# Query and key parts copied from SBUF to SBUF instead of through HBM, and row maxima turned by halves from batch 1 on

### Which function is being tuned?

```python
# x, ctx: (8, 256, 128) fp32; 16 heads of 8 columns; 8 experts, capacity 256
def attention(query, key, value):
    Q, K, V = heads(query @ Wq.T + bq), heads(key @ Wk.T + bk), heads(value @ Wv.T + bv)
    scores = einsum('bhqd,bhkd->bhqk', Q, K) / sqrt(8)
    return merge(einsum('bhqk,bhkd->bhqd', softmax(scores), V)) @ Wo.T + bo
x = x + tanh(g_xattn) * attention(layernorm(x), ctx, ctx)
# route: top-1 of 8 experts, tokens counted in order, those beyond the capacity dropped
x = x + tanh(g_ffn) * experts(layernorm(x))
```

### What does the change do?

The parts go from `parts` straight into `stack` by one DMA for each of the twelve products (six for queries, six for keys), so the scratch in HBM and both passes through it go. Within each group of 64 partitions a head's column d now has rows 8d to 8d+7: six parts and two rows of a `frame` (zeros on the query side, ones on the key side), which a DMA writes once for each stack; the last two rows of the group carry the maximum. The peaks read 62 rows instead of 48, the scores 64 instead of 50. The fronts of batches 1 and 2 move from before the first peaks to between them, some first fills go from VectorE to GpSimd, statistics and normalisation of later batches come one or two slots earlier, and only batch 0 handles maxima by quarters.

```diff
-HROWS = PARTS * HD
-SROWS = HROWS + 2
 GROUP = P // 2
+HROWS = GROUP - 2
+SROWS = GROUP
-BY_QUARTER = 3
+BY_QUARTER = 1
...
-    statistics1=-28, norm1=-28, turn_xn=-26, xnT=-26, project_qk=-25, qk=-25,
-    part0=-24, rest=-24, part1=-23, part2=-22, store0=-23, store1=-22, store2=-21, load_stack=-19,
+    statistics1=-30, norm1=-29, turn_xn=-26, xnT=-26, project_qk=-25, qk=-25,
+    part0=-24, rest=-24, part1=-23, part2=-22, place0=-23, place1=-22, place2=-21,
...
-NEARER = {1: 8, 3: 3}
-PLACED = {("store0", 1): -9, ("store1", 1): -8, ("store2", 1): -7, ("load_stack", 1): -6,
-          ("part0", 1): -9, ("rest", 1): -9, ("part1", 1): -8, ("part2", 1): -8,
-          ("part0", 2): -6, ("rest", 2): -5, ("part1", 2): -4, ("part2", 2): -3,
-          ("store0", 2): -3, ("store1", 2): -2, ("store2", 2): -1, ("load_stack", 2): 1}
-LATE = {3: -5, 4: -1, 5: 7, 6: 15, 7: 23}
+PLACED = {("project_qk", 1): -8, ("qk", 1): -8, ("part0", 1): -8, ("rest", 1): -8, ("part1", 1): -7, ("part2", 1): -7,
+          ("place0", 1): -7, ("place1", 1): -6, ("place2", 1): -5,
+          ("turn_xn", 2): -7, ("xnT", 2): -7, ("project_qk", 2): -6, ("qk", 2): -6,
+          ("part0", 2): -5, ("rest", 2): -5, ("part1", 2): -4, ("part2", 2): -4,
+          ("place0", 2): -4, ("place1", 2): -3, ("place2", 2): -2,
+          ("norm1", 3): -4, ("locate", 0): 17, ("kept", 0): 17}
+LATE = {3: -9, 4: -1, 5: 7, 6: 15, 7: 23}
...
+        q_places = ((0, 1, 2), (3, 4), (5,))
+        k_places = ((1, 3, 5), (2, 4), (0,))
+        def put(eng, batch, part, t, product):
+            eng.dma_start(stack[batch % STACKS][product::HD, t],
+                          parts[batch % 2][:, part, t, :]).then_inc(stack_in[batch % STACKS], DMA)
...
-            def store_part(batch, part):
-            def load_stack(batch):
+            def frame_stack(i):
+                for product in (PARTS, PARTS + 1):
+                    sp.dma_start(stack[i][product::HD], frame[:]).then_inc(framed[i], DMA)
+            def put_part(batch, part):
+                wait(sp, (part0_ready, part1_ready, part2_ready)[part], batch)
                 wait(sp, st_mm, batch - STACKS, UNITS, UNITS)
+                for product in q_places[part]:
+                    put(sp, batch, part, 0, product)
+                for product in k_places[part]:
+                    put(sp, batch, part, 1, product)
...
             for part in range(3):
-                store_first(part, 1)
-            for part in range(3):
-                store_first(part, 0)
-            load_first(1)
-            load_first(0)
+                put_first_keys(part)
+            for part in (1, 2):
+                put_first_queries(part)
+            frame_stack(1)
...
# GpSimd: order of the first work
             draw_first()
-            fill_ones(0)
+            fill_frame()
             first_root()
             draw_rest()
             roots(1)
             norm1(1)
             roots(2)
             norm1(2)
-            fill_ones(1)
...
+                if slot == -2:
+                    frame_last_values()
+                if slot == -1:
+                    zero_kept()
...
# ScalarE
             first_q()
+            wait(act, part0_ready, 0)
+            for product in q_places[0]:
+                put(act, 0, 0, 0, product)
             copy_xn(1)
-            copy_qk(1)
-            copy_xn(2)
-            copy_qk(2)
...
# VectorE
+            frame_values(0)
             first_statistics(0)
...
-            for i in range(3):
-                frame_values(i)
-            nc.vector.memset(kept[:], 0.0).then_inc(kept_zero, 1)
             gated_bias()
+            frame_values(1)
...
# TensorE
             turn_xn(1)
-            keep_busy(2)
-            project_qk(1)
-            keep_busy(2)
-            turn_xn(2)
-            keep_busy(2)
-            project_qk(2)
-            keep_busy(2)
+            keep_busy(4)
...
# host: rows of Wq, Wk, bq, bk
-        return rows.reshape(PAIRS, 2, HD, -1).transpose(2, 1, 0, 3).reshape(D, -1)
+        return rows.reshape(PAIRS, 2, HD, -1).transpose(1, 2, 0, 3).reshape(D, -1)
```

More of the change, by code:

```diff
@@ L60 @@
 TWO_ONES = 1.0019378662109375
-FRONT = ("statistics1", "norm1", "turn_xn", "xnT", "project_qk", "qk", "part0", "rest", "part1", "part2",
-         "store0", "store1", "store2", "load_stack")
-NEARER = {1: 8, 3: 3}
-PLACED = {("store0", 1): -9, ("store1", 1): -8, ("store2", 1): -7, ("load_stack", 1): -6,
[3 rows of a table removed]
-LATE = {3: -5, 4: -1, 5: 7, 6: 15, 7: 23}
+PLACED = {("project_qk", 1): -8, ("qk", 1): -8, ("part0", 1): -8, ("rest", 1): -8, ("part1", 1): -7, ("part2", 1): -7,
[5 more added lines that the diff above has]
+LATE = {3: -9, 4: -1, 5: 7, 6: 15, 7: 23}
 LATE_BIAS, LATE_WEIGHTS = 4, (10, 18)
@@ L78, in place @@
         return PLACED[work, batch]
-    return SLOTS * batch + AT[work] + (NEARER.get(batch, 0) if work in FRONT else 0)
+    return SLOTS * batch + AT[work]
 def due(slot, work):
@@ L104, in sem @@
             return es.enter_context(nc.semaphore(name))
-        qk_scr = [nc.dram_tensor(f"qk_scr{b}", (2, PARTS, HD, 2, PAIRS, SEQ), BF16, kind="Internal").ap()
-                  for b in range(NB)]
         mask_scr = [nc.dram_tensor(f"mask_scr{b}", (EXPERTS, SEQ), BF16, kind="Internal").ap() for b in range(NB)]
@@ L125, in build @@
         idle = sb("idle", [P, 512], BF16)
+        frame = sb("frame", [2 * HD, 2, PAIRS, SEQ], BF16)
         tg = sb("tg", [P, 2])
@@ L199, in build @@
         late_in = {b: sem(f"late_in{b}") for b in LATE}
-        idle_set, k0_mm, k0_ready, k0_split, k0_out = (
-            sem("idle_set"), sem("k0_mm"), sem("k0_ready"), sem("k0_split"), sem("k0_out"))
+        idle_set, k0_mm, k0_ready, k0_split = sem("idle_set"), sem("k0_mm"), sem("k0_ready"), sem("k0_split")
         wqk_in, wvo_in, we_in, pars_in, be_loaded = (
             sem("wqk_in"), sem("wvo_in"), sem("we_in"), sem("pars_in"), sem("be_loaded"))
-        parts_out = [sem("parts_out0"), sem("parts_out1")]
-        stack_in = [[sem(f"stack_in{i}_{half}") for half in range(2)] for i in range(STACKS)]
+        stack_in = [sem(f"stack_in{i}") for i in range(STACKS)]
+        frame_set, framed = sem("frame_set"), [sem(f"framed{i}") for i in range(STACKS)]
         max_in = [[sem(f"max_in{half}_{r}") for r in range(2)] for half in range(2)]
@@ L212, in build @@
         drawn, ident_ready, half_ready, const_ready = sem("drawn"), sem("ident_ready"), sem("half_ready"), sem("const_ready")
-        stack_ones, v_zero, v_ones, kept_zero = sem("stack_ones"), sem("v_zero"), sem("v_ones"), sem("kept_zero")
+        v_zero, v_ones, kept_zero = (
+            [sem(f"v_zero{i}") for i in range(3)], [sem(f"v_ones{i}") for i in range(3)], sem("kept_zero"))
         tg_ready, bias_mm, bias_ready, gbo_ready = sem("tg_ready"), sem("bias_mm"), sem("bias_ready"), sem("gbo_ready")
@@ L256, in wait @@
                 eng.wait_ge(s, count * unit)
-        def parts_landed(batch):
-            return (6 * (batch // 2 + 1) - (3 if batch % 2 == 0 else 0)) * DMA
         def stack_landed(batch):
-            return (2 * (batch // STACKS + 1) + (2 if batch % STACKS == 0 else 0)) * DMA
+            return 2 * PARTS * (batch // STACKS + 1) * DMA
+        q_places = ((0, 1, 2), (3, 4), (5,))
[3 more added lines that the diff above has]
+                          parts[batch % 2][:, part, t, :]).then_inc(stack_in[batch % STACKS], DMA)
         block = es.enter_context(nc.Block())
@@ L304, in load_stack @@
-            def load_stack(batch):
-                sp.wait_ge(parts_out[batch % 2], parts_landed(batch))
-                wait(sp, st_mm, batch - STACKS, UNITS, UNITS)
[L307 to L314, removed]
+            def frame_stack(i):
+                for product in (PARTS, PARTS + 1):
+                    sp.dma_start(stack[i][product::HD], frame[:]).then_inc(framed[i], DMA)
@@ new lines, in put_part, with put_first_keys @@
+            def put_part(batch, part):
+                wait(sp, (part0_ready, part1_ready, part2_ready)[part], batch)
+                wait(sp, st_mm, batch - STACKS, UNITS, UNITS)
+                for product in q_places[part]:
+                    put(sp, batch, part, 0, product)
+                for product in k_places[part]:
+                    put(sp, batch, part, 1, product)
+            def put_first_keys(part):
+                sp.wait_ge(k0_split, (1, 3, 4)[part])
+                for product in k_places[part]:
+                    put(sp, 0, part, 1, product)
@@ L316, in load_quarter, with put_first_queries @@
+            def put_first_queries(part):
+                sp.wait_ge((part0_ready, part1_ready, part2_ready)[part], 1)
+                for product in q_places[part]:
+                    put(sp, 0, part, 0, product)
             def load_quarter(batch, q):
@@ L346, in store_out @@
                 sp.dma_start(out[:, batch * TILES:(batch + 1) * TILES], res[:, batch]).then_inc(stored, DMA)
+            sp.wait_ge(frame_set, 2)
```

(67 more changed lines are left out.)

### What did one profiled run look like?

How to read it: one execution, slowest core, us unless ns; L and a number is a source line. 1 busy time by engine, 2 the same in 40 slices (tenths; PEclk the granted TensorE clock), 3 DMA queues, 4 the chain that set the end, 5 groups by cost and what they waited for, 6 DMA issues and landing times. The chain is left out here.

```text
span 188.3 us, 4743 instructions
## 1 busy us (share of the span) xinstructions
PE 163.1 (87%) x1583; PEld 95.3 (51%) x1584; DVE 139.5 (74%) x372; ACT 103.7 (55%) x242; POOL 108.1 (57%) x212
## 2 busy tenths in 40 slices
PE   7977688878986978799989999999999999969960
PEld 2533113434543534366657666676665666736550
DVE  2889996696998489839886986997898762159593
ACT  2332045686965566756676666676776666521230
POOL 3499804075746484658669857429426642964740
PEclk9999555999998799969999999999999999999997
DMA  5566696205395617751554364213003001300002
GB/s 163 173 189 215 135 252 174 74 7 163 82 221 167 179 49 218 211 136 54 173 148 80 100 201 106 81 33 113 5 31 112 5 1 39 105 28 3 0 14 71
DMA packets 22295, 20.31 MB, mean 108 GB/s; under 512 B 2032, under 2 KB 17920, under 8 KB 22272
## 3 DMA queue, kind: packets, MB, share of 16 engines
q1 hardware_dynamic: 21368, 19.20, 37.1%
q10 hardware_dynamic: 904, 0.81, 1.4%
HBM read 12.51 MB, written 7.36 MB: 106 GB/s over the span
## 5 line engine op out<-in xcount | busy, mean ns | idle before, releaser
L860 DVE TENSOR_REDUCE negmax<-peak_ps 128x2 f32<-128x512 f32 x128 | 81.9, 683 | 20.2 <-PE peak_ps L1183 19.4
L679 ACT ACTIVATE probs<-st_ps 128x512 f32<-128x512 f32 x128 | 70.9, 593 | 31.7 <-PE st_ps L1193 31.5
L1183 PE MATMUL peak_ps<-stack 48*128 48x256 bf16 x256 | 45.6, 289 | 8.1 <-DVE negmax L860 7.0
L1193 PE MATMUL st_ps<-stack 50*128 50x256 bf16 x256 | 43.7, 283 | 0.0
L1234 PE MATMUL o_ps<-probs,vaug 128*32 128x256 f32 x512 | 36.4, 404 | 0.0
L1183 PEld LDWEIGHTS peak_ps<-stack 48*128 48x128 bf16 x256 | 18.0, 96 | 32.3 <-DVE negmax L860 18.2
L531 POOL TENSOR_TENSOR masked<-x2T,mask 128x512 f32<-128x512 f32 x24 | 27.5, 1161 | 0.2 <-DMA mask<-mask_scr 0.2
L1326 PE MATMUL y_ps<-weT,masked 128*128 128x128 f32 x176 | 24.0, 280 | 0.0
L1326 PEld LDWEIGHTS y_ps<-weT,masked 128*128 128x128 f32 x176 | 21.4, 192 | 1.7 <-issue 0.9
L1234 PEld LDWEIGHTS o_ps<-probs,vaug 128*32 128x32 f32 x512 | 13.7, 112 | 11.2 <-issue 4.5
L1193 PEld LDWEIGHTS st_ps<-stack 50*128 50x128 bf16 x256 | 18.1, 96 | 1.9 <-ACT probs L679 0.8
(11 more groups left out here) (168 smaller groups left out, 258.5 us busy)
## 6 DMA issues: line engine op xcount, KB each, us to landing
stack<-qk_scr SPq DMA_DIRECT2D x28, 192.0 KB, 4.0
qk_scr<-parts SPq DMA_DIRECT2D x16, 192.0 KB, 2.4
mask<-mask_scr SPq DMA_DIRECT2D x6, 512.0 KB, 3.8
qk_scr<-parts SPq DMA_DIRECT2D x16, 128.0 KB, 2.2
qk_scr<-parts SPq DMA_DIRECT2D x16, 64.0 KB, 1.6
x_sb<-in_x SPq DMA_DIRECT2D x6, 128.0 KB, 3.0
stack<-qk_scr SPq DMA_DIRECT2D x8, 96.0 KB, 2.4
out<-res SPq DMA_DIRECT2D x6, 128.0 KB, 2.0
```

The source lines that it names most:

```text
L679: nc.scalar.activation(probs[:, s], st_ps[s % 2][:], ACT.Exp, scale=SCALE).then_inc(exp_ready, 1)
L860: nc.vector.tensor_reduce(negmax[:, half, :, r, p], peak_ps[s % 2][:].rearrange("z (t k) -> z t k", t=TILES), axis=AX.X, op=ALU.max, negat ...
L1183: made = nc.tensor.matmul(peak_ps[s % 2][:, t * SEQ:(t + 1) * SEQ], stack[batch % STACKS][rows, 0, pair, t * P:(t + 1) * P], stack[batch % ...
L1193: made = nc.tensor.matmul(st_ps[s % 2][:, t * SEQ:(t + 1) * SEQ], stack[batch % STACKS][rows, 1, pair, t * P:(t + 1) * P], stack[batch % S ...
```

### How fast was the old version?

| | |
|---|---|
| time, median of 3 runs | 191.44 us (190.47 to 191.54) |
| profiled execution, its own time | 190.01 us |
| its span in the profile | 188.3 us |
| PE busy | 163.1 us (87%) |
| DVE busy | 139.5 us (74%) |
| ACT busy | 103.7 us (55%) |
| POOL busy | 108.1 us (57%) |
| chain that ended last: PE, DVE, issue, POOL | 41%, 4%, 1%, 1% |
| DMA bytes; HBM read, written | 20.31 MB; 12.51 MB, 7.36 MB |

### What did the forecast say?

It took SyncE's queue as the bound before the first peaks, then VectorE and TensorE by turns in batches 1 and 2; 1.8 + 2.0 + 1.2 = 5.0 us took 191.4 to 186.4 us, range 183.8 to 189.9.

### Faster or slower?

Change in run time: +10.7%.

The changed kernel takes 211.8 us (median; 210.47 to 213.94) against 190.95 us of the kernel before measured with it: a ratio of 1.107, 95% interval 1.099 to 1.116. Forecast were 186.4 us. Some executions of a kernel fall into a slower state of the chip; medians here count them, ratios leave them out. The profiled execution took 210.47 us, its span is 208.7 us.

What follows compares the result with a forecast made beforehand.

Steps and rivals of the forecast that it cites:

- an earlier first maximum: Start of the kernel: with the second hop gone, the first maximum comes near 14.2 us, a gain of 1.8 us.
- the splitting of the maxima by halves on GpSimd: From batch 1 on: VectorE loses eight quarters' splitting, 2.6 us, TensorE four pairs of small transposes; counted as 2.0 us.
- earlier statistics: Later batches' statistics and normalisation one or two slots earlier: 1.2 us won of TensorE's 3.4 us waits for normalised x.
- a danger to the stacks: Batches 1 and 2: 8 us of placements each, stacks 3 us late, maxima behind GpSimd: 193.5 us; slower by over 1%, 0.09.
- 0.67 us per placement: Batch 0: SyncE's nine placements at the stores' mean issue time take 6.1 us from 6.5, so until 12.6.
- the 1.5 us for landing: Batch 0: estimated time for placements to land after their issue ends at 12.6, before the first maximum near 14.2.
- the only limit there: Before the first peaks: the kernel was taken to be bound by the SyncE queue.

### Why was the prediction wrong?

Forecast were 186.4 us, as the sum of three gains: an earlier first maximum (1.8 us), the splitting of the maxima by halves on GpSimd (2.0 us) and earlier statistics (1.2 us), with nothing set against them. Measured were 211.8 us against 190.95 us.

**The main cause.** The change replaces, for each batch from 3 on, six stores to HBM and four loads by twelve SBUF to SBUF placements, and SyncE's program has all twelve ahead of the small transfer of the first half's row maxima, in the three slots before it. Six placements issued in a row occupy SyncE's queue for 3.8 us, so 7.6 us of issuing stand in front of a 4 KB transfer for which TensorE waits two slots later; in the kernel before, the stores alone stood there, 2.7 us, and the loads behind. In the trace of the changed kernel the maxima of batches 1 to 5 are ready 1.9 to 3.3 us before they are issued, 13.5 us in all. With nothing altered but the slots of six of the twelve placements, moved behind that transfer, the kernel took 190.76 us instead of 211.8; with the maxima's transfers issued by ScalarE and the order kept it took 190.99 us. Either move takes the loss away but for half a per cent; the placements themselves, the traffic and the halves are the same in both.

The Trainium skill, "DMA: Bandwidth & Descriptors", section "Issuing engines are not separate DMA queues", says that initiating DMAs on several engines saves only the sequencer's time to initiate them, and that this time is usually small relative to the DMA. The first half agrees with these runs: the placements land in a median of 2.1 us whichever engine issues the maxima. The second doesn't help here: 0.6 us of issue against 2.1 us of landing is small for one transfer, but a row of twelve ahead of an urgent one cost 21 us of the kernel.

**The step that failed.** The sum has no term for SyncE's queue behind batch 0. The prediction did price the issue of placements, but only for the nine of batch 0, and for batches 1 and 2 as a danger to the stacks ("if both stacks come late by 3 us each"); it let the halves' maxima wait for GpSimd, not for SyncE. It never asked what else passes through the same queue in steady state: the maxima, the masks and the loads of inputs. That queue cost 21 us. The way in which it could end slower was therefore about the wrong victim. No stack was late in the middle of the kernel; the maxima were. The twelve placements in three slots were in the diff, two lines above the maxima's slots in the kernel's table, and the mean of 0.46 us per store in the middle of the kernel (two in 0.93 us at 105.77) could have been read from the same timeline.

```profile
104.45 1.27 SPq L331 DMA_DIRECT2D stack<-mT  x2
105.77 0.93 SPq L282 DMA_DIRECT2D qk_scr<-parts  x2
106.74 0.52 SPq L346 DMA_DIRECT2D out<-res  x1
107.30 0.99 SPq L282 DMA_DIRECT2D qk_scr<-parts  x2
108.80 0.30 SPq L336 DMA_DIRECT2D mask_scr<-keptT  x1
109.15 0.81 SPq L282 DMA_DIRECT2D qk_scr<-parts  x2
110.06 0.37 SPq L342 DMA_DIRECT2D mask<-mask_scr  x1
112.72 1.28 SPq L331 DMA_DIRECT2D stack<-mT  x2
114.11 3.07 SPq L314 DMA_DIRECT2D stack<-qk_scr  x4
```

This is SyncE's queue in the kernel before, from the second half's maxima of one batch to the first half's of the next: all that stands between is issued by 110.43, the queue is free until the maxima at 112.72, and the long loads come behind them. That gap of 2.3 us was the slack which the placements used up. By these rows the estimate would have been 7.6 - 2.7 = 4.9 us more of issuing against 2.3 us of slack, 2.6 us of delay for each batch; the five delays measured are 2.7 us on average.

**The start.** Forecast: the first maximum at 14.2 us, a gain of 1.8. Measured: 14.29 us. As a number the estimate holds, in part by luck. Its 0.67 us per placement was too long (nine took 5.74 us, to 12.29 instead of 12.6); the 1.5 us for landing, which it took from no row, came out (the first peaks start at 13.78); and the 0.5 us of these peaks before VectorE can start was left out. Nor was SyncE's queue the only limit there, as the prediction had it: with the projections of batches 1 and 2 put back before the first peaks and the placements kept, the first maximum comes at 16.1 and 16.4 us, no earlier than before the change (16.04 us), since TensorE is then busy with the fronts until 15.7 to 16.0 us. The gain needs the fronts moved, and that has the price given below.

**The halves.** Forecast: 2.0 us for taking the splitting by quarters off VectorE in batches 1 and 2. With the maxima issued by ScalarE, going back to quarters there cost 4.3 us (195.32 against 190.99), or 3.4 us by the ratios to the kernel before; batches 1 and 2 themselves take 3.3 us more. The direction was right and the term too small; the runs don't say how it divides between VectorE's splitting and the quarters' transposes on TensorE.

**Earlier statistics.** Forecast: 1.2 us of TensorE's 3.4 us of waits for normalised x. In the kernel with only the placements moved, TensorE's wait for it is 4.1 us in two waits. The four of batches after the first peaks, 2.4 us together, are gone, which is more than was counted; the one before the first peaks is left (0.97 us, 0.95 before); and one of 3.1 us is new, in batch 0. It belongs to the next point.

**What the prediction did not count.** The diff also drops the table that held batch 3's whole front back by three slots (`NEARER`), so that it comes three slots earlier and not one or two. With it and the fronts of batches 1 and 2 between the first peaks, batch 0 takes 20 to 21 us instead of 13.8 in every run that has both. TensorE's timeline of the changed kernel shows it:

```profile
14.61 1.22 PE L1138 MATMUL front_ps<-ctxT,w_sb 128*128 128x256 f32 x2
15.62 1.06 PE L1139 MATMUL front_ps<-xnT,w_sb 128*128 128x256 f32 x2
16.61 1.03 PE L1181 MATMUL peak_ps<-stack 62*128 62x256 bf16 x4
...
30.22 0.69 PE L1118 MATMUL front_ps<-ident,xn 128*128 128x128 f32 x2 [3.15 <-POOL xn L452]
```

The projections stand between the peaks in TensorE's order, at half the full clock (granted 0.50 over all of batch 0, 0.61 in the kernel before), where they filled the time of the first transfers before; and batch 3's transposes now come so early that TensorE stands 3.15 us for GpSimd, which still makes batch 2's parts. With batch 3's front alone three slots later batch 0 took 15.0 us, at a clock of 0.68; the fronts of batches 1 and 2 put back as well took it to 13.5 us. So batch 3's front is most of the stretch. This is not the cause of the measured loss, since taking it back left the time at 210.6 to 213.0 us as long as the queue stood. With the queue mended it stands against the gains: in the profiled executions, to the first maximum -1.7, batch 0 +6.1, batches 1 to 3 together -5.4 us, the rest +0.4, and by the medians the kernel comes out at 1.005 of the one before (1.002 to 1.008). That the stretch costs this much in the end is not shown, for the fronts put back and the maxima issued by ScalarE together give no less (191.62 us): batches 1 and 2 are then 4.5 and 1.9 us longer than with the fronts between the peaks. In each of the three kernels with batch 3's front put back VectorE stands in batch 1 for the inputs of batch 4 (5.64, 3.32 and 3.26 us), whose loads SyncE issues behind batch 2's placements, 8 to 11 us later than the kernel before does. So the same queue had a second victim at the start; what it is worth is open, as no run took that wait alone away.

**The clock.** Part of the loss is paid after the waits. After the 3.70 us stand in batch 5 the granted clock is 0.50 from 131.5 to 139.5 us, and the batch's last two slots take 7.4 us; with the maxima on time the clock there is 1.00 and the same two slots take 4.3 us. About 3 of the 6.5 us between those two batches are clock, by these rows.

### What carries over to other kernels?

When a change turns few transfers into many, write down per engine that issues them everything that passes through its queue in one period, with the issue time of each row and the slot in which its consumer needs it; here an urgent 4 KB transfer behind twelve others paid their issue time, with the DMA engines idle for three quarters of the time. Before taking such a change back, try its order: small urgent transfers first, the bulk that has slots to spare behind them, or on another engine's queue. And a limit that holds the whole pipeline hides the others: two changes that shortened batch 0 by 6 and 8 us moved the time by little or nothing, and the second brought nothing with the maxima's wait gone either.

### What was not expected of the hardware?

The issue of one placement, 64 KB in rows of 512 bytes, occupies SyncE's queue for a median of 0.598 us (ScalarE's 0.627), while a store of 64 to 192 KB from the same tile to HBM took 0.440 us, a load of a 192 KB share of the stack 0.432 us, and a transfer of 4 KB of maxima 0.617 us. So in this case the issue time doesn't follow the bytes, and the total went from 10 issues of 4.4 us (six times 0.440, four times 0.432) to 12 of 7.2 us per batch although the bytes moved by the whole kernel fell from 20.31 to 15.06 MB.

After the start of their issue the 4 KB of maxima let TensorE go on in 1.9 to 2.0 us in batches 1 and 2 of the changed kernel, but only in 2.7 to 2.9 us in batches 3 to 5, where the mask's 512 KB had been issued directly ahead of them. No run separates the two, so whether the large transfer slowed the small one is open.
